# Local attention in a 16-layer kernel: queries, keys and values of a tile signalled one by one

### What does this kernel compute?

```python
def _layer(x, wqkv, qs, ksc, wo, lg, lb, w1, b1, w2, b2):
    h = shift_token(x)
    q, k, v = jnp.split(h @ wqkv, 3, axis=-1)        # 8 heads of 64
    q, k, v = (to_heads(q), to_heads(k), to_heads(v))
    q = l2norm(q) * qs                               # t / max(norm(t), 1e-12)
    k = l2norm(k) * ksc
    q, k = rotary_xpos(q, k)                         # q*cos*scale + rotate_half(q)*sin*scale
    o = local_attention(q, k, v)                     # windows of 64, softmax
    x = x + o.transpose(0, 2, 1, 3).reshape(b, n, INNER) @ wo
    ...                                              # norm and gated feed-forward
```

### Which lines change?

Queries, keys and values of a tile become three stages on TensorE, each with a signal of its own; squares, sums and powers are taken for queries and keys apart (512 columns or 8 heads at a time instead of 1024 or 16), and the second tile's query and key matmuls each wait for one rotation, its value matmul for the copy of the values. The TURNS strings of all four engines are new, since there are more stages.

```diff
     "tensor": (2,
-        "0011110000010101101000101000101010001010110110011010111010111010011010101000010010100010101101100110"
+        "0011110000010100000101010010111001100110010010101101100110101101011101010001010001010110100100110101"
...
-                for s in (yield start + 2 + 9 * t):
-                    if t == 0:
-                        pe.wait_ge(*sig("shift_ready", s).next(pe))
-                        if l == 0:
-                            pe.wait_ge(*sig("zero_set", s).next(pe))
-                    else:
-                        pe.wait_ge(*sig("terms_ready", s).next(pe, 2))
-                        pe.wait_ge(*sig("v_copied", s).next(pe))
-                    for c in range(3):
-                        last = pe.matmul(bank(s, c), sh(s, t), w[f"L0f_wqkv{l}"][:, c * BANK:(c + 1) * BANK], start=True, stop=True)
-                    last.then_inc(*sig("qkv_made", s).up())
+                for c in range(3):
+                    for s in (yield start + 2 + 0.4 * c + 9 * t):
+                        if t == 0 and c == 0:
+                            pe.wait_ge(*sig("shift_ready", s).next(pe))
+                            if l == 0:
+                                pe.wait_ge(*sig("zero_set", s).next(pe))
+                        elif t == 1:
+                            pe.wait_ge(*sig("terms_ready" if c < 2 else "v_copied", s).next(pe))
+                        pe.matmul(bank(s, c), sh(s, t), w[f"L0f_wqkv{l}"][:, c * BANK:(c + 1) * BANK], start=True, stop=True)\
+                          .then_inc(*sig("qkv_made" if c < 2 else "v_ready", s).up())
...
-                for s in (yield start + 4.6 + 9 * t):
-                    qT, kT, v, a0, a1, rows_, rr, _, sq, _ = loc_buf(s)
-                    act.wait_ge(*sig("qkv_made", s).next(act))
-                    act.activation(sq[:, 0:1024], psum[s][:, 0:1024], ACT.Square).then_inc(*sig("square_ready", s).up())
-                    act.activation(v[:, t * VL:(t + 1) * VL], bank(s, 2), ACT.Identity).then_inc(*sig("v_copied", s).up())
+                for part in range(2):
+                    for s in (yield start + 4.6 + 0.4 * part + 9 * t):
+                        act.wait_ge(*sig("qkv_made", s).next(act))
+                        act.activation(loc_buf(s)[8][:, part * BANK:(part + 1) * BANK], bank(s, part), ACT.Square)\
+                           .then_inc(*sig("square_ready", s).up())
+                for s in (yield start + 5.4 + 9 * t):
+                    act.wait_ge(*sig("v_ready", s).next(act))
+                    act.activation(loc_buf(s)[2][:, t * VL:(t + 1) * VL], bank(s, 2), ACT.Identity)\
+                       .then_inc(*sig("v_copied", s).up())
...
-                for s in (yield start + 7.5 + 8.5 * t):
-                    rr = loc_buf(s)[6 + t]
-                    pool.wait_ge(*sig("sums_ready", s).next(pool))
-                    pool.nop(nofuse=True)
-                    pool_done(pool, pool.tensor_scalar(rr, rr, 1e-24, 1.0, ALU.max, ALU.mult))
-                    pool_done(pool, pool.tensor_tensor(rr, rr, minus_half[:, 0:16], ALU.pow))
                 for part in range(2):
+                    for s in (yield start + 7.5 + 1.5 * part + 8.5 * t):
+                        r8 = loc_buf(s)[6 + t][:, part * 8:(part + 1) * 8]
+                        pool.wait_ge(*sig("sums_ready", s).next(pool))
+                        pool.nop(nofuse=True)
+                        pool_done(pool, pool.tensor_scalar(r8, r8, 1e-24, 1.0, ALU.max, ALU.mult))
+                        pool_done(pool, pool.tensor_tensor(r8, r8, minus_half[:, 0:8], ALU.pow))
                     for s in (yield start + 9.5 + 1.5 * part + 8.5 * t):
...
-                for s in (yield start + 6 + 9 * t):
-                    sq = loc_buf(s)[8]
-                    dve.wait_ge(*sig("square_ready", s).next(dve))
-                    done(dve, "sums_ready", dve.tensor_reduce(loc_buf(s)[6 + t], sq[:, 0:1024].rearrange("p (h d) -> p h d", h=16),
-                                                              AX, ALU.add), s)
                 for part in range(2):
+                    for s in (yield start + 6 + 1.7 * part + 9 * t):
+                        sq = loc_buf(s)[8][:, part * BANK:(part + 1) * BANK]
+                        dve.wait_ge(*sig("square_ready", s).next(dve))
+                        done(dve, "sums_ready", dve.tensor_reduce(loc_buf(s)[6 + t][:, part * 8:(part + 1) * 8],
+                                                                  sq.rearrange("p (h d) -> p h d", h=8), AX, ALU.add), s)
                     for s in (yield start + 7.5 + 1.7 * part + 8.5 * t):
```

More of the change, by code:

```diff
@@ L80 @@
     "gpsimd": (1,
-        "0010011010010011101001011101000010011111101000000111111010100100010001111110100000011111101001101001"
-        "10100110010100111000101011010101100101"),
+        "0010011010001010110011011101000000010111111110100000000111111110011001000001000111111110100000000111"
+        "111110001110100110100110010100111000101011010101100101"),
     "scalar": (2,
-        "1001011100100100110000101111000101010111100100110010100111000101010111100110100101011100001010011100"
-        "0101010111100100110010100111000101010111100110100000000100000000111110011111111111000000000100110111"
@@ L86 @@
[L86 to L89, removed]
-    "tensor": (2,
-        "0011110000010101101000101000101010001010110110011010111010111010011010101000010010100010101101100110"
[L92 to L97, removed]
@@ L98 @@
-    "vector": (4,
[L99 to L105, removed]
+        "1001011100100100000010100010111111101001010101110101000010100001011011111010100101011101010110010101"
@@ new lines @@
+        "1100000000001101111110100101010111010100001010000101101111101010010101110101000101000000000000011110"
+        "0101011111111111000000000111011110111011100010001000100011001100110111101000111011000000000000111110"
+        "0101011111111111000000000111011110111011100010001000100011001100110111101000111011000000000000111110"
+        "0101011111111111000000000111111011110111010110100000000000010000111001010111111111110000000001110111"
+        "10101111101110100100110110010110100101"),
@@ new lines @@
+    "tensor": (2,
+        "0011110000010100000101010010111001100110010010101101100110101101011101010001010001010110100100110101"
+        "0100101101100110101101011101101101110010000100000011011001001101010010101101100110101101011101010001"
+        "0100010101101001001101010100101101100110101101011101100110010000000110000010010110101101100110110101"
+        "1001011101010101001010001001000000001100000100010010010100100110110010011011011101111111011101111111"
+        "0111110110010000011000001001011010110110011011010110010111010101010010100010010000000011000001000100"
+        "1001010010011011001001101101110111111101110111111101111101100100000110000010010110101101100110011101"
+        "1011101011010111110101001100100100000000001001011010110110011011010110010111010111011011110010101010"
+        "0110101100101011100100110101"),
@@ new lines @@
+    "vector": (4,
+        "0000010100011110011101011001010100101011011001100101010011000011000110111111001000111000110111000111"
+        "1010101000010010111100100011100011011100011110100010101110110101010010010011000001100011111100100011"
+        "1000110111000111101010100001001011110010001110001101110001111010001010000101100010010011000010100000"
+        "0000111111111111001011111111100000101101011010011011010010100010100010100100110000101000000000111111"
+        "1111110010111111111000001011010110100110110100101001001000101001001100001010000000001111111111110010"
+        "1111111110000111010111000110001101000100010000001010000000001111111111110010111111111000001110011001"
+        "01010000111110100011011001111001011001110101000110110100"),
```

### Where does the old version spend its time?

The page is one execution under the profiler, slowest core; times in us unless marked ns, Lnnn a source line. Parts: engine busy times, 40 slices in busy tenths (PEclk is TensorE's granted clock), DMA queues, the critical chain, the costliest instruction groups (busy, mean ns, idle before and its releaser), DMA issues.

```text
span 8180.0 us, 100770 instructions
## 1 busy us (share of the span) xinstructions
PE 5450.8 (67%) x40706; PEld 3666.6 (45%) x40706; DVE 4941.3 (60%) x9904; ACT 2671.0 (33%) x4244; POOL 1667.0 (20%) x1806
## 2 busy tenths in 40 slices
PE   1678636786367863678636786367864688646886
PEld 0446424464244642456424564245542455424554
DVE  6663576635766457664576645766457654576545
ACT  0334313343133431334313343133431334313343
POOL 3220142201322014210142101421014210132101
PEclk7889768897688976889768898688886888768888
DMA  2000000000000000000000000000000000000000
GB/s 78 1 1 1 2 2 1 1 1 1 2 1 1 1 2 2 1 1 1 1 2 1 1 1 1 2 1 1 1 1 2 1 1 1 3 1 1 1 1 2
DMA packets 20226, 26.35 MB, mean 3 GB/s; under 512 B 4400, under 2 KB 16560, under 8 KB 19504
## 3 DMA queue, kind: packets, MB, share of 16 engines
q1 hardware_dynamic: 19760, 19.90, 0.7%
HBM read 17.80 MB, written 2.10 MB: 2 GB/s over the span
## 4 chain that ended last, share of the span: by engine, by line
PE 51%; DVE 32%; ACT 9%; POOL 4%; issue 3%; SPq 0%; DMA 0%; DVEq 0%; POOLq 0%; ACTq 0%
PE psum L1478 5%; PE psum L1009 5%; PE psum L422 5%; PE psum L1460 5%; PE psum L1088 3%; DVE maxima L899 3%; PE psum L802 3%; DVE arena L1241 3%; ACT arena L695 3%; PE psum L1052 2%; PE psum L404 2%; PE psum L826 2%; POOL rstd L382 2%; DVE arena L473 2%; PE psum L741 2%
## 5 line engine op out<-in xcount | busy, mean ns | idle before, releaser
L381 POOL TENSOR_SCALAR rstd<-mv 128x2 f32<-128x2 f32 (+3 forms) x496 | 99.0, 200 | 5560.3 <-DVE mv L368 3407.8
L404 PE MATMUL psum<-ident,tok 128*128 128x128 f32 x416 | 109.3, 354 | 922.0 <-DVE tok L511 521.0
L695 ACT ACTIVATE arena<-psum 128x1024 f32<-128x1024 f32 (+1 forms) x512 | 496.5, 970 | 423.1 <-PE psum L826 422.8
L899 DVE TENSOR_REDUCE maxima<-psum 128x4 f32<-128x1024 f32 (+1 forms) x512 | 572.4, 1149 | 63.0 <-PE psum L775 62.0
L1009 PE MATMUL psum<-L0f_wqkv,arena 128*128 128x512 f32 x768 | 456.0, 740 | 163.6 <-DVE arena L1214 136.2
L1241 DVE RECIPROCAL arena<-psum 128x256 f32<-128x256 f32 x256 | 449.1, 1754 | 141.2 <-PE psum L1088 137.6
L1460 PE MATMUL psum<-arena,L1f_w 128*128 128x256 f32 x2048 | 526.5, 381 | 0.0
L1478 PE MATMUL psum<-arena,L1f_w 128*128 128x256 f32 x2048 | 522.2, 379 | 0.0
L404 PEld LDWEIGHTS psum<-ident,tok 128*128 128x128 f32 x416 | 55.9, 171 | 1011.2 <-DVE tok L511 532.3
L382 POOL TENSOR_TENSOR rstd<-rstd,minus_half 128x2 f32<-128x2 f32 (+3 forms) x528 | 487.8, 924 | 44.2 <-POOL rstd L381 0.2
L1499 ACT ACTIVATE arena<-psum 128x512 f32<-128x512 f32 x512 | 305.5, 597 | 558.7 <-PE psum L1478 558.5
(11 more groups left out here) (374 smaller groups left out, 12679.2 us busy)
## 6 DMA issues: line engine op xcount, KB each, us to landing
L1f_w<-in_L1f_w SPq DMA_DIRECT2D x2, 2048.0 KB, 10.5
tok<-in_x SPq DMA_DIRECT2D x16, 128.0 KB, 2.2
out<-resid SPq DMA_DIRECT2D x16, 128.0 KB, 1.8
L0f_wqkv<-in_L0f_wqkv SPq DMA_DIRECT2D x2, 768.0 KB, 5.7
L3b_dec<-in_L3b_dec SPq DMA_DIRECT2D x1, 768.0 KB, 8.1
L0f_w<-in_L0f_w SPq DMA_DIRECT2D x2, 341.0 KB, 6.4
L0a_w<-in_L0a_w SPq DMA_DIRECT2D x2, 256.0 KB, 3.2
L0f_wo<-in_L0f_wo SPq DMA_DIRECT2D x2, 256.0 KB, 6.3
```

The lines of the kernel that those rows point to most:

```text
L404: last = pe.transpose(psum[s][:, b * BANK + i * P:b * BANK + (i + 1) * P], src(s, i), w["ident"][:])
L695: act.activation(p, src, ACT.Exp, scale=a.scale).then_inc(*sig("exp_done", s).up())
L899: dve.tensor_reduce(maxima[s][:, at:at + 4].rearrange("p (i h) -> p h i", h=2), psum[s][:, first * BANK:(first + 2) * BANK].rearrange("p ( ...
```

### How long did it take before?

| what | value |
|---|---|
| median of 3 runs | 8178.74 us (8174.94 to 8193.2) |
| profiled execution, time and span | 8181.92 us, 8180.0 us |
| TensorE matmul, busy | 5450.8 us (67%) |
| VectorE, busy | 4941.3 us (60%) |
| ScalarE, busy | 2671.0 us (33%) |
| GpSimd, busy | 1667.0 us (20%) |
| chain that ended last, by engine | PE 51%, DVE 32%, ACT 9%, POOL 4% |
| mean granted TensorE clock | 0.821 |

### Did it help?

Change in run time: -1.4%.

| kernel | median | ratio to before, 95% interval |
|---|---|---|
| before | 8185.97 us (8174.94 to 8193.96, 4 runs) | |
| changed | 8069.18 us (8066.07 to 8076.97, 4 runs) | 0.9862 [0.985, 0.9875] |

A forecast was written before the change was run, and what follows sets the result against it. Latency more than any engine was taken to bound the start of local attention. Of 136 + 48 = 184 us of waits, 60% is 110 us, less 5 us: 8179 - 105 = 8074 us, predicted as 8075 us, range 7985 to 8160 us.

The forecast's parts named there:

- The stage is bound by latency: Start of local attention: waits bound it more than any engine; one tile takes 9.31 us, 5.12 us before its first rotation.
- The first rotation starts 3 us sooner, 2.2 us after the first matmul: Local attention's start: query rotation begins after a third of the matmuls, half a square and half a sum, about 3 us sooner.
- 136 us of waits for rotations can be had: Projection matmuls: the second tile's wait for the first tile's rotations, 136.2 of TensorE's 163.6 us of waiting there, counted as removable.
- 48 us of waits for GpSimd at the transposes can be had: Transposes: they wait 6.0 us a round for GpSimd, 48 us in 8 rounds; a shorter power starts normalization 1.3 us earlier.
- 60% of it shows in the end, 105 us net: Whole run: 60% of 184 us of waits, 110 us, since samples overlap and waits move on; less about 5 us for VectorE.
- the sum: Removable TensorE waits added up: about 136 us for rotations at the projections and 48 us for GpSimd at the transposes, 184 us.
- The 5 us put in for extra VectorE work: Whole run: about 5 us subtracted from the gain for extra VectorE work on the path, an estimated 0.1 us a tile.
- The new order could make one sample queue behind the other's waits, 8250 us: Interleaving of two samples, fixed per engine: every tile loses about a microsecond net, ending near 8250 us; chance of slower 0.10.

### Why was the prediction right?

The main cause is that the start of local attention was a chain of whole steps, and the change lets each next step begin on a part of the one before. The finer signals and halved steps alone, put into the engine order of the old kernel, took 8067.8 us against 8179.4 (ratio 0.9859, 95% interval 0.984 to 0.9877), the same as the full change (0.9862, 0.985 to 0.9875). The rewritten order added nothing that can be told from noise.

No single piece of the split carries it. In the old order, letting queries and keys be signalled ahead of the values alone gave 0.9945; with the second tile's matmuls waiting by part as well 0.9896; with halved squares, sums and powers instead 0.9887; all three 0.9859. From 0.9945 these two pieces give 0.0049 and 0.0058 one at a time and 0.0086 together; with intervals of about 0.0017 either way on each ratio, what is missing to their sum is within noise. With the two of them and one signal after the values it was 0.9898. So whichever of the three is taken out, most of the gain stays; the waits by part alone and the halves alone were not run. How the gain of the halves divides among square, sum and power was not tried.

Another cause can be ruled out as the main one. VectorE's closing additions and GpSimd's scalings take longer where they overlap, and in the changed kernel they no longer do. But with squares, sums and powers whole and only the signals and waits split, in the old order, they kept nearly their old cost (additions 197.1 us for 202.7, scalings 292.3 us for 293.4), and that kernel was still 1.0% faster.

The points of the prediction, one by one:

- *The stage is bound by latency.* Right. The second tile's first matmul came 10.35 us after the first tile's before and 5.93 us after the change, as means, with the same number of matmuls. One layer of one sample became 3.8 us shorter. But the distance between the tiles is not itself the gain: with the finer signals and halved steps in the old order it was 8.13 us, and the run took the same time.
- *The first rotation starts 3 us sooner, 2.2 us after the first matmul.* Right for a sample's first tile, not for its second. As means over six rounds the first tile's rotation started 6.00 us after its first matmul before and 3.14 us after the change, 2.86 us sooner; where nothing else stood between it took 2.51 us. The second tile's started 7.35 us after its first matmul and now 6.93, only 0.42 us sooner: it writes the buffer that the first tile's transposes read, and VectorE now stood idle 73.6 us until those were done, where its idle time at this step had been 2.5 us in all. The halves cost 0.60 and 0.69 us, as taken; the query matmul with its handover was 1.16 us, where a third of three matmuls, 0.95, was put in.
- *136 us of waits for rotations can be had.* The right place, and the share taken of it was near: TensorE's wait for rotations at the projections fell from 136.2 to 63.4 us, by 53% where 60% was taken.
- *48 us of waits for GpSimd at the transposes can be had.* This term failed. That wait was 48.5 us before and 47.8 after, and 70.6 us with the finer signals and halved steps in the old order, at no loss of the gain. The power did get shorter, 1.67 us for 2.92, but the power was no longer what held the scaling behind it. In the changed kernel GpSimd stood idle 204.9 us ahead of its scalings until a rotation was done, where that had been 34.5 us; most of this (190.6 us) lies at the second tile's queries, whose rotation waits for the first tile's transposes. TensorE's wait lies at the transposes of the same second-tile queries, in both kernels. What fell there was the wait for ScalarE's copies, from 48.9 to 28.9 us.
- *60% of it shows in the end, 105 us net.* 117 us were measured. TensorE's idle time at projections and transposes together fell from 260.9 to 167.2 us, by 93.7, of which the copies that the sum had left out are 20. Over the whole span TensorE's idle time fell by 73.0 us; the other 40.7 us of the shorter span are busy time, which fell from 5450.8 to 5410.1 us at the same 40706 matmuls, with the mean granted clock at 0.832 where it was 0.821, and which the sum did not have. That the total came so near was luck in part. The gain does not hang on the busy time: the finer signals and halved steps in the old order had 5448.7 us of it and 105.4 us less idle time, and took the same time. The 5 us put in for extra VectorE work are shown by no run: the sums took 174.0 us in all for 155.7, and how much of these 18 us lay on the path is open.
- *The new order could make one sample queue behind the other's waits, 8250 us.* It did not happen in the changed kernel, but it is a real hazard of this order: with the steps made whole again under it the kernel took 8750 us, 7% more than before. It leaves TensorE 1.2 us of other work between the first tile's projections and the second's, where there had been 3.1, and TensorE idled 286.3 us at them, where the changed kernel idled 89.6; that is only part of the loss. (A microsecond for each of 128 tiles would be 8307 us; 8250 us takes the losses of the two samples of a round as overlapping.) The new order needs the split; the split does not need the new order.

### What carries over to other kernels?

Where a chain of engines hands over a whole tile at each step and no engine is full, cut the handover before the work: a signal for the part that the next engine can use is worth time even if no arithmetic goes. Test the pieces under the order that the old kernel had; under an order that was made for the cut kernel, a piece undone measures the order's stall and not the piece. And before a wait is counted as removable, ask what its releaser will wait for next: GpSimd's power got shorter, but then GpSimd waited for a rotation, and TensorE's wait for GpSimd stayed.

### What did the runs show of the hardware?

VectorE's addition and GpSimd's multiplication slow each other where they overlap, and the one that starts second is the one that is slowed. The addition at the end of a rotation (128x512 f32, both inputs in SBUF) took 0.69 us in its median in all kernels, but up to 1.57 us before. One such case from the kernel before, first VectorE's and then GpSimd's timeline:

```profile
1309.72 1.37 DVE L1214 TENSOR_TENSOR arena<-arena 128x512 f32<-128x512 f32 x1
```
```profile
1309.50 1.04 POOL L1190 TENSOR_TENSOR arena<-arena 128x512 f32<-128x512 f32 x1
```

GpSimd's scaling was running until 1310.54 us, and the addition that was started inside it ended 0.55 us later. The other way round, a scaling that was started 0.11 us into an addition:

```profile
1300.08 0.69 DVE L1214 TENSOR_TENSOR arena<-arena 128x512 f32<-128x512 f32 x1
```
```profile
1300.19 1.48 POOL L1190 TENSOR_TENSOR arena<-arena 128x512 f32<-128x512 f32 x1
```

Before, all 55 additions that began inside a scaling took 0.95 us or more, and all 73 scalings that began inside an addition 1.13 us or more, where 1.04 us is the median; those that began first kept their length. Over the run these additions took 202.7 us before and 177.1 after, where the longest of 256 is 0.694 us: in the changed kernel the two no longer meet. The Trainium skill, in "SBUF — State Buffer", section "Who interferes with whom", has it that a VectorE instruction with two SBUF inputs contends with a GpSimd instruction that reads SBUF; the trace agrees for the multiplication (1.37 us against 0.69). For the power it does not: the power reads SBUF too, and the 128 additions that ran beside one in the kernel before took 0.694 us at most.

GpSimd's power costs by the column: 2.92 us for 128x16, 1.67 us for 128x8 and 0.70 us for 128x2 (all f32); an estimate from the three is 0.16 us a column and 0.4 us beside. Halving it costs 2 x 1.67 - 2.92 = 0.42 us a tile in sum.
